# Layer norm + state-space scan + mixture of experts: four neighbouring tokens on a partition, the first u on VectorE

### What is the reference?

```
xn  = (x - mean) / sqrt(var + 1e-5)
dt  = softplus(xn @ dt_w.T + dt_b);  A = -exp(log_A)              # log_A: 256 x 32
b   = xn @ B_w.T + B_b;  c = xn @ C_w.T + C_b
h_t = exp(A * dt_t) * h_{t-1} + (dt_t * xn_t) * b_t               # over 1024 steps
y_t = sum_n h_t * c_t + D_skip * xn_t
moe = top 2 of softmax(xn @ wg), capacity T/4 per expert, relu(xn @ w1 + b1) @ w2 + b2
out = x + y + moe
```

### What does the change do?

A group's tokens are laid out as partition p holding tokens 4p to 4p+3, in place of p, 128+p, 256+p and 384+p. xn gets the width of a DRAM row, with zeros in the places of the gates, so that one partition's load is 4 KB in one piece and its store 4128 bytes in one piece. TensorE writes its transposes with a stride of four columns, so that `xnt` stays in token order. The four xn buffers now reach 32 values into the second half of h, so that GpSimd clears this half after the layer norm and not before it. The store of the gates waits for all xn stores. The first u (of two row groups) is made by VectorE after the slot tokens are ready, and GpSimd goes to the first gathers without it.

```diff
--- before.py
+++ after.py
@@ -65,7 +65,7 @@
     dtx_d = nc.dram_tensor("dtx_rows", [2 * D, S], F32, kind="Internal").ap()
 
     def groups(a):
-        return a.rearrange("(i j p) d -> i p j d", p=P, j=G)
+        return a.rearrange("(i p j) d -> i p j d", p=P, j=G)
 
     with ExitStack() as ctx:
         def sb(name, shape, dt=F32):
@@ -121,7 +121,7 @@
         dt = sb("dt", [P, GPP, S])
         dtx = sb("dtx", [P, GPP, S])
         xt_in = dt[:].rearrange("p a t -> p (a t)").rearrange("p (a j d) -> p a j d", a=U, d=D)
-        xn = h[:, 0:GPP].rearrange("p a t -> p (a t)").rearrange("p (a j d) -> p a j d", a=U, d=D)
+        xn = h[:].rearrange("p a t -> p (a t)")[:, 0:U * G * (D + 2)].rearrange("p (a j d) -> p a j d", a=U, d=D + 2)
         logit, best = (dtx[:, i, :].rearrange("p (i e) -> p i e", e=E) for i in range(2))
         oh = [dtx[:, 2, :].bitcast(BF16)[:, k * S:(k + 1) * S].rearrange("p (i e) -> p i e", e=E) for k in range(2)]
         best_h = best.rearrange("p i e -> p (i e)").bitcast(BF16)[:, 0:NT * E].rearrange("p (i e) -> p i e", e=E)
@@ -306,7 +306,7 @@
         @block.sync
         def _(sp):
             start_at_one(sp, *xn_out, b_st, dt_st, dtx_st, xr_turned)
-            x_g, xn_g = groups(xf), groups(xn_d[:, 0:D])
+            x_g, xn_g = groups(xf), groups(xn_d)
 
             def load_x(par, grp):
                 sp.dma_start(xt_in[:, par], x_g[bass.ds(grp, 1)].rearrange("a p j d -> (a p) j d")).then_inc(x_in[par], 16)
@@ -549,7 +549,8 @@
                 pe.wait_ge(xnt_done, pos - 1 + XNT0)
                 for k in range(KD):
                     for j in range(G):
-                        mm = turn(bank[:, 2 * (pos % 2) + k, j * P:(j + 1) * P], xn[:, pos % U, j, k * P:(k + 1) * P], True)
+                        mm = turn(bank[:, 2 * (pos % 2) + k, :].rearrange("p (t j) -> p j t", j=G)[:, j, :],
+                                  xn[:, pos % U, j, k * P:(k + 1) * P], True)
                 mm.then_inc(turned, 1)
 
             def logits(n):
@@ -782,7 +783,6 @@
         def _(act):
             start_at_one(act, evac_done, a_ready, c_ready, y_evac, gate_ready, rows_done)
             act.sem_inc(xnt_done, XNT0)
-            act.sem_inc(xn_act, XNA0)
             act.wait_ge(setup_dve, 1)
             act.wait_ge(aggr_done, 1)
 
@@ -813,7 +813,7 @@
                     act.wait_ge(xn_out[r], 16 * (pos // U) + 1)
                     act.wait_ge(turned, pos - U + 1 + TURNED0)
                 for j in range(GV, G):
-                    ins = act.activation(xn[:, r, j, :], xt_in[:, r, j, :], ACT.Identity,
+                    ins = act.activation(xn[:, r, j, 0:D], xt_in[:, r, j, :], ACT.Identity,
                                          scale=rstd[:, s2, j:j + 1], bias=shift[:, s2, j:j + 1])
                 ins.then_inc(xn_act, 1)
 
@@ -887,6 +887,8 @@
             first_prep(1)
 
             act.wait_ge(gates_ready, 1)
+            for r in range(U):
+                act.wait_ge(xn_out[r], 16 * (NGRP // U) + 1)
             act.dma_start(xn_d[:, D:D + 2].rearrange("(i p) d -> p i d", p=P), gates[:]).then_inc(gates_out, 16)
 
             with long_loop(act, NG // 2) as qq:
@@ -1070,13 +1072,15 @@
         @block.gpsimd
         def _(pool):
             start_at_one(pool, u_ready, prep_done)
+            for r in range(U):
+                ins = pool.memset(xn[:, r, :, D:D + 2], 0.0)
+            ins.then_inc(xn_act, XNA0)
             pool.memset(o_sb[:], 0.0).then_inc(zeroed, 1)
             pool.memset(y_sb[:], 0.0).then_inc(zeroed, 1)
             pool.memset(wg_wide[:], 0.0).then_inc(wg_ready, 1)
             pool.wait_ge(consts_in, 16 * 8)
             pool.wait_ge(wg_ready, 1)
             pool.tensor_copy(wg_wide[:, :, 0:E], wg_sb[:]).then_inc(wg_ready, 1)
-            pool.memset(h[:, GPP:2 * GPP, :], 0.0).then_inc(zeroed, 1)
 
             pool.memset(ones_h[:], 1.0).then_inc(b2_split, 1)
             pool.wait_ge(weights_in, 16 * 8)
@@ -1086,6 +1090,10 @@
                 if r < 2:
                     pool.tensor_tensor(b2_rest[:], b2_rest[:], b2_cut[:, r, :], ALU.subtract).then_inc(b2_split, 1)
                     pool.wait_ge(b2_split, 2 * r + 3)
+            for r in range(U):
+                pool.wait_ge(xn_out[r], 16 * (NGRP // U) + 1)
+            pool.wait_ge(turned, NGRP + TURNED0)
+            pool.memset(h[:, GPP:2 * GPP, :], 0.0).then_inc(zeroed, 1)
             pool.dma_start(b2_d.rearrange("r (p c) -> p r c", p=P), b2_cut[:]).then_inc(b2_out, 16)
             pool.wait_ge(b2_out, 16)
             pool.dma_start(b2_parts[:, 0:E * D], b2_d).then_inc(b2_in, 16)
@@ -1147,11 +1155,6 @@
                 pool.tensor_tensor(u[:, gp:gp + 2, :], dtx[:, gp:gp + 2, :],
                                    b_sb[:, jb, :].unsqueeze(1).to_broadcast([P, 2, S]), ALU.mult).then_inc(u_ready, 1)
 
-            pool.wait_ge(oh_used, 2 * NT // OHB + 2)
-            pool.wait_ge(b_in[0], 16)
-            for g in (0, 1):
-                pool.wait_ge(dtx_in[g], 16)
-            make_u(0, 0)
             pool.wait_ge(gates_out, 16)
             pool.wait_ge(map_ready, 1)
             for j in range(SJ):
@@ -1283,7 +1286,7 @@
                     dve.wait_ge(xn_out[r], 16 * ii + 1)
                     dve.wait_ge(turned, grp - U + 1 + TURNED0)
                     for j in range(GV):
-                        ins = dve.tensor_scalar(xn[:, r, j, :], xt_in[:, r, j, :], mv[:, s2, j, 0:1],
+                        ins = dve.tensor_scalar(xn[:, r, j, 0:D], xt_in[:, r, j, :], mv[:, s2, j, 0:1],
                                                 rstd[:, s2, j:j + 1], ALU.subtract, ALU.mult)
                     ins.then_inc(xn_done, 1)
 
@@ -1377,6 +1380,11 @@
             link(dve.tensor_tensor(map_f[:], map_f[:], map_low, ALU.add))
             link(dve.tensor_copy(tok, map_f[:]))
             dve.tensor_scalar(tok, tok, T - 1, None, ALU.bitwise_and).then_inc(map_ready, 1)
+            dve.wait_ge(b_in[0], 16)
+            for g in (0, 1):
+                dve.wait_ge(dtx_in[g], 16)
+            dve.tensor_tensor(u[:, 0:2, :], dtx[:, 0:2, :], b_sb[:, 0, :].unsqueeze(1).to_broadcast([P, 2, S]),
+                              ALU.mult).then_inc(u_ready, 1)
             dve.wait_ge(map_ready, 1)
             dve.tensor_scalar(slot_k[:, 0:E * LPE, 0], map_f[:], float(T), None, ALU.is_lt)
             dve.tensor_scalar(slot_k[:, 0:E * LPE, 1], map_f[:], float(T), None, ALU.is_ge)
```

### What does the profiler show before the change?

The page is one execution under the profiler, slowest core; times in us unless marked ns, Lnnn a source line. Parts: engine busy times, 40 slices in busy tenths (PEclk is TensorE's granted clock), DMA queues, the critical chain, the costliest instruction groups (busy, mean ns, idle before and its releaser), DMA issues.

```text
span 3664.3 us, 61784 instructions
## 1 busy us (share of the span) xinstructions
PE 3047.8 (83%) x16364; PEld 2037.0 (56%) x16364; DVE 3581.4 (98%) x2138; ACT 2644.1 (72%) x5125; POOL 3253.3 (89%) x1332
## 2 busy tenths in 40 slices
PE   5678888888888888888888888888888888888886
PEld 3455555555555555555555555555555555555554
DVE  7889999999999999999999999999999999999998
ACT  5557777777777777777777777777777777777776
POOL 1039999999999999999999999999999999999997
PEclk8789999999999999999999999999999999999999
DMA  8974565655556565665566555655656555565656
GB/s 258 255 183 132 156 173 175 186 162 164 154 159 170 163 170 162 186 174 141 151 186 176 162 169 168 186 137 156 173 175 186 163 163 156 158 169 164 171 164 177
DMA packets 336733, 626.10 MB, mean 171 GB/s; under 512 B 50230, under 2 KB 221389, under 8 KB 336144
## 3 DMA queue, kind: packets, MB, share of 16 engines
q1 hardware_dynamic: 265728, 536.81, 45.3%
q0 software_dynamic: 54272, 85.27, 13.4%
q10 hardware_dynamic: 16400, 0.13, 0.7%
HBM read 513.60 MB, written 125.78 MB: 174 GB/s over the span
## 4 chain that ended last, share of the span: by engine, by line
PE 34%; issue 24%; ACT 18%; DVE 17%; DMA 3%; ACTq 2%; POOL 1%; DVEq 0%; SPq 0%; POOLq 0%
PE bank L702 14%; PE bank L711 12%; DVE hc L1398 8%; DVE h L1410 7%; ACT bank L907 6%; ACT ht L952 5%; PE bank L663 3%; PE bank L539 2%; ACT gate L996 2%; ACT zv L846 1%; ACT bcv L851 1%; ACT gate L1002 1%; DMA dt<-x 1%; DMA bc_rows<-bcv 1%; PE bank L674 1%
## 5 line engine op out<-in xcount | busy, mean ns | idle before, releaser
L1147 POOL TENSOR_TENSOR u<-dtx,b_sb 128x2048 f32<-128x2048 f32 x513 | 2416.6, 4711 | 37.7 <-DMA dtx<-dtx_rows 14.7
L1410 DVE TENSOR_TENSOR_SCAN h<-bank,u 128x1024 f32<-128x1024 f32 x1024 | 2287.9, 2274 | 9.2 <-POOL u L1147 6.5
L907 ACT ACTIVATE bank<-dt,a_neg 128x1024 f32<-128x1024 f32 x1026 | 1127.5, 1106 | 193.7 <-DVE h L1410 165.4
L702 PE MATMUL bank<-xgt,w_sb 128*128 128x256 f32 x4096 | 1011.6, 390 | 232.8 <-ACT ht L952 216.4
L1398 DVE TENSOR_TENSOR hc<-h,bank 128x2048 f32<-128x2048 f32 x514 | 1163.1, 2263 | 8.6 <-ACT bank L991 6.5
L702 PEld LDWEIGHTS bank<-xgt,w_sb 128*128 128x128 f32 x4096 | 738.5, 190 | 575.2 <-issue 495.0
L711 PE MATMUL bank<-w_sb,ht 128*128 128x256 f32 x4096 | 934.8, 381 | 0.0
L711 PEld LDWEIGHTS bank<-w_sb,ht 128*128 128x128 f32 x4096 | 760.6, 190 | 113.8 <-issue 15.7
L952 ACT ACTIVATE ht<-bank,b_sb 128x256 f32<-128x256 f32 x1024 | 422.8, 463 | 321.1 <-PE bank L702 294.5
L663 PE MATMUL bank<-hc,rsum 128*32 128x512 f32 x4112 | 547.6, 605 | 1.3 <-DVE hc L1398 1.3
L1134 POOL DMA_INDIRECT out_rows<-o_sb,sidx x258 | 415.1, 1609 | 47.0 <-issue 37.9
(11 more groups left out here) (133 smaller groups left out, 1981.7 us busy)
## 6 DMA issues: line engine op xcount, KB each, us to landing
b_sb<-bc_rows SPq DMA_DIRECT2D x258, 512.0 KB, 4.2
c_sb<-bc_rows SPq DMA_DIRECT2D x258, 512.0 KB
dtx<-dtx_rows SPq DMA_DIRECT2D x132, 512.0 KB
dt<-dt_rows SPq DMA_DIRECT2D x132, 512.0 KB, 5.4
w_sb<-w SPq DMA_DIRECT2D x18, 1024.0 KB, 5.4
dt_rows<-dt_n SPq DMA_DIRECT2D x137, 128.0 KB, 3.8
dtx_rows<-dtx_n SPq DMA_DIRECT2D x137, 128.0 KB
dt<-x SPq DMA_DIRECT2D x33, 512.0 KB, 5.7
```

The source lines that it names most:

```text
L702: mm = pe.matmul(m_ps[:, c, :], w1_sb[:, kk, ch * P:(ch + 1) * P], xgt[:, kk, :], start=(kk == 0), stop=(kk == KD - 1))
L907: act.activation(a_ps[k % 2], dt[:, k % GPP, :], ACT.Exp, scale=a_neg[:, col:col + 1]).then_inc(a_ready, 1)
L1147: pool.tensor_tensor(u[:, gp:gp + 2, :], dtx[:, gp:gp + 2, :], b_sb[:, jb, :].unsqueeze(1).to_broadcast([P, 2, S]), ALU.mult).then_inc(u_r ...
L1410: dve.tensor_tensor_scan(h[:, k, :], a_ps[k % 2], u[:, k % UB, :], 0.0, ALU.mult, ALU.add).then_inc(scan_done, 1)
```

### How long did it take before?

| what | value |
|---|---|
| span of the profiled execution | 3664.3 us |
| mean granted TensorE clock | 0.985 |
| busy share: TensorE, VectorE, ScalarE, GpSimd | 83%, 98%, 72%, 89% |
| VectorE scan of 128x1024, 1024 times | 2274 ns each |
| VectorE multiply of 128x2048 (L1398), 514 times | 2263 ns each |
| GpSimd multiply of 128x2048 (u, L1147), 513 times | 4711 ns each |
| load of x, 512 KB, issue to landing | 5.7 us median |
| store of xn, 512 KB, issue to landing | 4.8 us median |
| first gather issued | 261.28 us |
| first scan starts | 263.12 us |
| third scan starts, after 2.00 us of waiting for u | 271.79 us |

### What was predicted before the run?

It took VectorE as the layer norm's limit once transfers sped up, the step loop keeping its work. Gains of 12 + 1 + 3 = 16 us, less 1, gave 3672 - 15 = 3657 us, 8 times in 10 between 3649 and 3668.

### What happened to the run time?

Change in run time: -0.31%.

| | before | changed |
|---|---|---|
| median | 3671.82 us (8 runs, 3668.85 to 3675.4) | 3660.53 us (8 runs, 3657.85 to 3665.29) |
| ratio | | 0.9969, 95% interval 0.9959 to 0.9979 |
| the profiled execution: time, span | 3666.01, 3664.3 us | 3658.2, 3656.5 us |

The kernel became 11.3 us faster. The two profiled executions differ by less, 7.8 us in the span, because that of before lies 5.8 us under its median and that of after 2.3 us under its own. The milestones of the two spans, from VectorE's timeline, show where the 7.8 us come from; a stretch is the difference of two neighbouring milestones.

A forecast was written before the change was run, and what follows sets the result against it.

The forecast's parts named there:

- the two collisions of VectorE and GpSimd: Before the change: clearing h holds up two small VectorE operations, 3.82 us together; u on GpSimd a cast, 3.78 us.
- with 4 KB pieces the transfers stop being the limit; three quarters of VectorE's wait of 16.7 us go, 12 us: Layer norm: 32.1 MB need about 89 us in place of 115, VectorE becomes the limit; 12 us gained.
- stores may gain less than loads: Layer norm transfers: the reason for taking only three quarters of VectorE's 16.7 us wait for x, 12 us.
- moving the clearing frees 3.3 us at the start, and may take 2.5 back in the routing: Clearing of h, moved to about 125 us on the routing chain: 1 us net gain.
- without u on GpSimd, 3 us: Before the third scan: slot numbers, gathers and GpSimd's second u come 3.5 us earlier; 3 us counted as gain.
- less 1 for a step loop that starts in another phase: Step loop behind the head: 1 us taken off the summed gain of 16 us.
- The slower way out: Strided transposes and the clearing before routing and bias loads lengthen each of 32 groups by 0.4 us: about 3683 us; slower 0.05.

### Why was the prediction right, and where it was not?

The prediction was 3657 us, 15 us under before, within 3649 to 3668; measured were 3660.53 us, 11.3 us under. Direction and range held, and each of the three parts gained something, but the largest was sized at twice its worth. That the total came within 4 us owes something to luck: by the runs with one part each the layer norm was put 5.6 us and u 1.3 us too high, and the clearing 2.1 us too low. The layer norm is here the time from VectorE's first statistics to its last normalised group.

**Main cause.** The new token layout, which moves a partition's load and its store in the layer norm as one piece of about 4 KB each and not as four of 1 KB. With this layout alone the kernel was 6.4 us faster (3670.55 against 3676.92 us), and the layer norm took 108.3 us where it had taken 113 to 114. The gain needs the stores in one piece: with the whole change but the stores back in 1 KB pieces it was gone (3674.4 against 3674.88 us, the layer norm 118.4 us in place of 107.5). What the loads' longer pieces bring beside such stores was not measured by itself, nor was the length of the pieces separated from where they lie in DRAM. The rest are the two collisions of VectorE and GpSimd: the clearing moved alone brought 3.1 us in the median, with an interval that just includes no change, but 3.3 us at the start of the trace; u on VectorE alone brought 1.7 us in the median, which alone can't be told from nothing, and 2.3 us in the trace.

**Predicted: with 4 KB pieces the transfers stop being the limit; three quarters of VectorE's wait of 16.7 us go, 12 us.** This step failed. In the two profiles the layer norm went from 113.15 to 107.48 us, 5.7 us, and the waits from 16.7 to 11.8 us. The rate in it was right: I had scaled 362 GB/s from a later stretch, and the DMA engines did work at 357 GB/s while busy, where it had been 301. What was wrong was to divide the whole stage's bytes by it (32.1 MB, 89 us) and set that against VectorE's busy time. Both are averages over a stage with two kinds of stretches. While VectorE does routing operations for 4.7 us, the four buffers are filled and the DMA engines then stand still, at 0 GB/s from 76 to 78 us. Between these pauses a group's load and store, 1.05 MB, would need 2.9 us even at 362 GB/s, more than VectorE's 2.64 us for a group (the spacing of two groups' statistics without a wait). And in those stretches the DMA engines were not full: from 20 to 69 us their share was 0.92 at 326 GB/s, where it had been 1.01 at 303 GB/s, so the rate rose by 8%, and not by the 15 to 20% that 362 GB/s are over 314 or 303. What fills the last gap is open. TensorE's logits, for which ScalarE waits, look unlikely: with half of them left out ScalarE's waits for them fell from 11.6 to 5.1 us, and the layer norm still took 107.5 us. It is hardly the order in which a group's store and load are issued: with the load first it took 106.6 us. A kernel without any logits there, or with more buffers, was not run.

**Predicted: stores may gain less than loads.** Not as far as the runs go: the longer loads alone gained nothing, and the longer stores, once the loads were long, took 10.9 us off the layer norm. Loads in 4 KB pieces with stores in 1 KB pieces made the layer norm 118.4 us long, longer than the 113 to 114 us with everything in 1 KB pieces.

**Predicted: moving the clearing frees 3.3 us at the start, and may take 2.5 back in the routing.** The first half held: two small operations took 0.53 us in place of 3.82. The second did not: nothing was given back. The clearing now runs for 3.51 us from 124.47 us; for 2.38 us of that VectorE waits for ScalarE anyway, and the three VectorE operations that start in it take their usual 0.42 us each. I had found the right place for the clearing but not looked at what VectorE does there. The start gained 4.5 us in all, as the constants, queued behind the first four loads of x, also came 1.1 us sooner; they came 0.6 us sooner with the layout alone, and 0.9 us later with the clearing moved alone. In the five kernels with long loads they were used from 11.2 to 11.8 us on, in the three with short loads from 12.3 to 13.3 us.

The Trainium skill (SBUF — State Buffer, on the port pair that VectorE and GpSimd share) calls this pair an exclusive lock: whichever of a GpSimd operation and a VectorE operation in a two-port mode starts first has it for its whole length. The trace agrees: the cast started 0.9 us into GpSimd's u and ended 0.15 us after it (259.93 and 259.78 us), and the same cast took 0.29 us with u gone.

**Predicted: without u on GpSimd, 3 us.** Right in its mechanism, a little too high: from the map's clearing to the third scan 18.43 us became 16.15. The cast gave back 3.5 us and the gather began 3.5 us sooner; but its first part now took 2.18 us in place of 1.13, beside VectorE's u of 2.28 us, and so GpSimd's second u ended only 2.3 us sooner, counted from the map's clearing.

**Predicted: less 1 for a step loop that starts in another phase.** In the profiles the loop behind the third scan took 3392.5 us before and 3395.8 after; with single parts it took 3392.0 to 3394.1, with the stores back in 1 KB pieces 3396.5, and with the load issued before the store 3393.1. The three kernels that leave the first u on GpSimd took 3392.0 to 3393.1, and the four with it on VectorE and all of the logits 3393.1 to 3396.5. These are single executions, so the runs don't settle whether the loop gives a part of u's 2.3 us back, as the median of 1.7 us would allow. The stretch from the layer norm to the map varies more, from 122.9 to 130.2 us over all of these executions, in kernels with and without the change. This is why the parts were read from their own stretches and from medians of several runs, not from one span.

**The slower way out**, strided transposes that lengthen the groups while the transfers gain nothing, did not happen: in the layer norm eight transposes took from 1.06 to 1.94 us, most often one of these two within 0.04 us, with the stride and without it.

### What carries over to other kernels?

Work out a stage's limit for each kind of stretch in it, not as bytes over rate for the whole: transfers cannot use the pauses of the engine that frees their buffers beyond the depth of these buffers. When pieces are made longer, price loads and stores apart, and try each side alone. A small VectorE operation that takes ten times its usual length and ends with a GpSimd operation is a collision; move the GpSimd work to where VectorE waits for another engine.

### What did the runs show of the hardware that was not expected?

- One kind of piece can spoil the other. Loads in 4 KB pieces beside stores in 1 KB pieces landed in 6.6 us, beside stores of 4128 bytes in 5.4 us; loads in 1 KB pieces beside stores in 1 KB pieces landed in 5.7 us. The DMA engines' rate while busy was 291, 357 and 301 GB/s. Whether it is the stores' length or that their 1 KB pieces lie 1032 bytes apart was not separated: no run here changed the row's width.
- The Trainium skill (DMA: Bandwidth & Descriptors, Specifications) gives 512 bytes as the least transfer for line rate. Here pieces of 1 KB, twice that, reached 301 GB/s and pieces of 4 KB 357 GB/s in the same stage, so the measurement decides: in these transfers 1 KB pieces did not reach the rate of the longer ones. Where the pieces lie in DRAM changed with their length.
- Writing a transpose to PSUM with a stride of four float32 columns cost nothing: in the layer norm eight 128x128 transposes took from 1.06 to 1.94 us with it and without it, and the ten shortest took 1.06 to 1.10 us in both kernels. The Trainium skill (SBUF — State Buffer, the note on SBUF "cachelines") says that non-contiguous PSUM access significantly slows matmuls; for these float32 transposes the traces show otherwise.
- A gather issued by GpSimd beside VectorE's multiply of two SBUF operands took 2.18 us for its first part, and ended 1.0 us after the multiply (2.17 us in the kernel whose only change is u on VectorE); it took 1.13 us beside VectorE's short operations. The cause isn't separated: in the first two kernels GpSimd had also idled for 9.3 us before the gather, in the other for 1.5 us.
